# Scans over pairs of segments in the first unit, bias products moved behind the mean, two dt stages in banks of their own, the last store awaited later, and a new interleaving of the streams

## The chip, the cores and the metric

The program runs on the eight cores of one Trainium2 chip; each core computes one image of the batch of eight, and its experts' choice is looked at over the whole batch at the end. The metric is the device time in microseconds (us) of the slowest core. A run before took 665.54 us in the median of three (662.59 to 666.38).

## What is computed

Two residual layers over an image of 384 channels and 32 by 32 positions, which layer 0 reads as a sequence of 1024 tokens.

```python
# layer 0: x = x + L0(gn(x))
t = (t - mu) * rsqrt(var + 1e-5) * ln_w + ln_b
xm, z = split(t @ in_proj_w.T)                    # 768 channels each
xc = silu(causal conv of 3 taps over xm + conv_b)
dt, Bm, Cm = split(xc @ x_proj_w.T, [24, 40])     # 24 + 16 states + 16 states
dt = softplus(dt @ dt_proj_w.T + dt_proj_b)
h[t] = exp(dt * A) * h[t-1] + dt * xc * Bm        # 768 channels x 16 states
y = ((h * Cm).sum over states + xc * D) * silu(z)
t = gelu((y @ out_proj_w.T) @ mlp_w1.T + mlp_b1) @ mlp_w2.T + mlp_b2
# layer 1: x = x + L1(gn(x))
#   softmax gate over 4 experts, the best 2; every chosen expert is a two-layer ReLU MLP
```

## The kernel before

**Tiles and units.** Layer 0 takes the 1024 tokens of its image in three units of 256, 384 and 384 columns. In a unit the recurrence runs slot by slot: 32 slots (16 states for each half of the 768 channels), and in a slot three segments, one for each block of 128 channels. For a segment ScalarE writes the decay exp(dt*A) into one of three PSUM banks (`da`, banks 3 to 5; `scan_act`, L758), VectorE scans along the columns (`scan_dve`, L789, one instruction a segment) and writes the states to a ring `hh` of four slots. For a slot GpSimd multiplies the input dt*x by the row of B (`scan_pool`, L738; for slot 0 segment by segment, L726) into a ring `vv` of three slots. TensorE then transposes the states in chunks of 128 columns (`scan_pe`, L880, three transpositions a chunk, into banks 0 to 2), and each transposed chunk is weighted by C and summed into `yy` or `yq`: a chunk marked I is set by ScalarE (L811), M is a multiply-add on VectorE (`mac_dve`, L858), P is scaled by ScalarE (L832, L825) and added by GpSimd (L845). In unit 0 a slot has two chunks: of the 16 states the first chunk's kinds are IPMPMPPMPMPPMPMP, the second's IMMMMMMMMMMMMMMM. The letters with the numbers below, as M2c0, are a kind, its slot and its chunk.

**Two streams on each engine.** Beside this scan stream each engine has a dense stream. It holds, in the order of one list, the stages of three units at once: what follows the scan of the unit before (Y, O, M1, M2), the present unit's Z, and the next unit's preparation: group norm (GN), mean (MU, L1120 on TensorE and L1131 on VectorE), variance (VAR, L1140, L1151, L1159, L1162), normalisation (L1170), input projection (XM, L1190) with the convolution (L1206, L1218), projection to dt, B and C (XP, L1238, L1250), C transposed (CT, L1265), and the dt stages (DT0 to DT5: product L1295, softplus in three steps L1307, L1309, L1311, maximum and sum L1323, times x L1332). Dense products share two PSUM banks, 6 and 7. The order in which an engine issues the two streams is a string of digits for each engine, `WEAVE`: 1 takes the next piece of the dense stream, 0 the next operation of the scan stream (`woven`). All instructions of an engine run in that order.

**Ahead of unit 0** nothing can be scanned: the dense stream alone prepares unit 0. It also computes the bias that the layer norm's offset gives behind the projection, with one-column products (`bias_pe`, L1402) in three parts of 6, 12 and 18, and scales the weights (`scale_dve`, L1392). B's rows go through DRAM to all partitions (L1255, `rows_sync` L706).

**Behind unit 2** `finish` computes the rest of its MLP, and layer 1 follows. At its end three stores of 256 KB (L2209) write the second half of the image, and SyncE waits for them (L2211). Behind the block all engines read a flag from memory (`values_load`, L200) and branch on it (L208): where the batch as a whole lacks an expert the images are passed around, else a barrier ends the program.

## Time and profile before

| what | value |
|---|---|
| median of three runs | 665.54 us (662.59 to 666.38) |
| the profiled execution's own time | 664.76 us |
| its span (first to last instruction of the slowest core, core 0) | 662.6 us |
| spans of cores 1 to 7 | 660.3, 652.1, 650.2, 649.9, 648.0, 641.9, 648.4 us |
| mean granted TensorE clock of cores 0 to 7 | 0.873, 0.877, 0.929, 0.922, 0.919, 0.924, 0.917, 0.932 |
| busy on core 0: TensorE, its weight loads | 549.2 us (83%), 396.0 us (60%) |
| busy on core 0: VectorE, ScalarE, GpSimd | 481.1 us (73%), 408.2 us (62%), 326.8 us (49%) |
| unit 0, 1, 2 on core 0, from a unit's first scan to the next's | 110.4, 153.2, 144.5 us |

The busy shares are means over stages with different limits, so the table bounds nothing by itself; which engine bounds a stage is read from that stage. The own time is 2.2 us above the span. The granted clock is the share of TensorE's full 2.4 GHz that its records show.

### The profile page before, as it was taken

The page shows a single profiled execution, that of the slowest core. Times are in us where ns is not written, and L with a number is a line of the kernel's source. Part 1 is how long each engine was busy: PE and PEld are TensorE (multiplying, and loading weights), DVE is VectorE, ACT ScalarE, POOL GpSimd, SP SyncE. Part 2 cuts the span into 40 slices and gives each one's busy share as a digit, 9 for nine tenths or more (in the row PEclk, how much of TensorE's full clock was granted, in tenths as well). Part 3 has the DMA queues.
Part 4 walks back from the last instruction along what each step waited for, and adds up shares of the span by engine and source line. Part 5 has one row for each costly group of instructions (what it writes and reads, how often), then busy time and mean ns, then how long its engine had stood idle before and what let it go on. Part 6 is the DMA issues. An engine that isn't in the chain of part 4 may idle for free. (4 is left out here: it accounts for less than half of the span.)

```text
span 662.6 us, 7617 instructions; the slowest of 8 cores (641.9 to 662.6 us)
## 1 busy us (share of the span) xinstructions
PE 549.2 (83%) x2397; PEld 396.0 (60%) x2397; DVE 481.1 (73%) x767; ACT 408.2 (62%) x765; POOL 326.8 (49%) x211
## 2 busy tenths in 40 slices
PE   1896777876679887888689998999999879999994
PEld 1772444453446544566556555565669867878783
DVE  3242689779989998897999978799733456495931
ACT  0253865888787888994676899874235645434430
POOL 0001666579967997788898878789210000000000
PEclk9986588987599999998878888888888987999998
DMA  7502620035600000156510010001079200200101
GB/s 217 150 1 40 68 22 0 3 48 95 111 33 25 25 24 3 42 101 133 115 52 1 25 47 24 25 24 49 25 235 326 88 0 1 65 0 1 49 0 52
DMA packets 18214, 38.86 MB, mean 59 GB/s; under 512 B 2973, under 2 KB 10717, under 8 KB 17654
## 3 DMA queue, kind: packets, MB, share of 16 engines
q1 hardware_dynamic: 16256, 28.47, 19.0%
q10 hardware_dynamic: 1910, 9.84, 4.7%
q8 instruction: 20, 0.33, 0.2%
q14 instruction: 28, 0.23, 0.1%
HBM read 36.65 MB, written 1.65 MB: 58 GB/s over the span
## 5 line engine op out<-in xcount | busy, mean ns | idle before, releaser
L738 POOL TENSOR_TENSOR vv<-big,bb 128x1152 f32<-128x1152 f32 (+1 forms) x95 | 223.9, 2365 | 3.5 <-DMA bb<-b_rows 3.3
L789 DVE TENSOR_TENSOR_SCAN hh<-bank,hl,vv 128x384 f32<-128x384 f32 x192 | 187.7, 1003 | 2.3 <-POOL vv L738 1.2
L758 ACT ACTIVATE bank<-big,a_neg 128x384 f32<-128x384 f32 (+1 forms) x288 | 152.0, 542 | 58.9 <-DVE hh L789 57.5
L880 PE MATMUL bank<-ident,hh 128*128 128x128 f32 x768 | 145.8, 313 | 47.5 <-DVE hh L789 42.3
L880 PEld LDWEIGHTS bank<-ident,hh 128*128 128x128 f32 x768 | 105.4, 157 | 113.3 <-DVE hh L789 69.6
L858 DVE SCALAR_TENSOR_TENSOR yy<-bank,ct,yy 128x384 f32<-128x384 f32 x162 | 98.2, 606 | 32.8 <-PE bank L880 32.1
L845 POOL TENSOR_TENSOR yy<-yy,big 128x384 f32<-128x384 f32 x60 | 59.9, 999 | 54.1 <-ACT big L832 54.1
L789 DVE TENSOR_TENSOR_SCAN hh<-bank,vv 128x256 f32<-128x256 f32 x96 | 61.9, 676 | 5.5 <-ACT bank L758 3.2
L1053 PE MATMUL bank<-big,wring 128*128 128x256 f32 (+1 forms) x144 | 50.4, 479 | 2.8 <-DVE ct L1278 1.0
L1082 PE MATMUL bank<-hid,wring 128*128 128x256 f32 (+1 forms) x144 | 49.8, 486 | 2.1 <-DMA wring<-in_w_m 2.1
L832 ACT ACTIVATE big<-bank,ct 128x384 f32<-128x384 f32 x76 | 43.1, 567 | 12.1 <-PE bank L880 12.1
L1190 PE MATMUL bank<-xn,w_in 128*128 128x386 f32 (+1 forms) x108 | 39.3, 499 | 4.8 <-DVE xn L1170 2.3
L992 PE MATMUL bank<-xn,w_in 128*128 128x384 f32 (+1 forms) x108 | 39.6, 486 | 2.6 <-DVE xc L1218 2.3
L1082 PEld LDWEIGHTS bank<-hid,wring 128*128 128x128 f32 x144 | 28.4, 213 | 12.3 <-issue 7.9
L1053 PEld LDWEIGHTS bank<-big,wring 128*128 128x128 f32 x144 | 26.9, 207 | 12.3 <-issue 6.2
L726 POOL TENSOR_TENSOR vv<-big,bb 128x256 f32<-128x256 f32 x3 | 2.1, 726 | 63.0 <-DMA bb<-b_rows 62.6
L1848 PE MATMUL bank<-xg_hi,we_hi 128*128 128x512 f32 x72 | 29.2, 405 | 0.9 <-DVE xg_lo L1878 0.9
L1848 PE MATMUL bank<-hb_hi,we_hi 128*128 128x512 f32 x72 | 28.2, 392 | 1.8 <-DVE hb_lo L1971 1.8
L1190 PEld LDWEIGHTS bank<-xn,w_in 128*128 128x128 f32 x108 | 20.8, 210 | 14.5 <-DVE xc L1218 3.9
L845 POOL TENSOR_TENSOR yq<-yq,big 128x384 f32<-128x384 f32 x16 | 16.0, 1000 | 26.1 <-ACT big L832 26.1
L1850 PE MATMUL bank<-xg_hi,we_lo 128*128 128x512 f32 x72 | 28.8, 400 | 0.0
L1849 PE MATMUL bank<-xg_lo,we_hi 128*128 128x512 f32 x72 | 28.7, 399 | 0.0
(198 smaller groups left out, 921.6 us busy)
## 6 DMA issues: line engine op xcount, KB each, us to landing
wring<-in_w_m SPq DMA_DIRECT2D x24, 384.0 KB, 3.6
bb<-b_rows SPq DMA_DIRECT2D x6, 768.0 KB, 11.0
w_raw<-in_w_m SPq DMA_DIRECT2D x12, 384.0 KB, 6.9
big<-in_w_in ACTq DMA_DIRECT2D x1, 2304.0 KB, 9.6
big<-in_w1e ACTq DMA_DIRECT2D x1, 2304.0 KB, 17.5
big<-in_w2e ACTq DMA_DIRECT2D x1, 2304.0 KB, 24.2
xn<-in_x SPq DMA_DIRECT2D x2, 768.0 KB, 9.0
bb<-b_rows SPq DMA_DIRECT2D x3, 512.0 KB, 24.5
```

The lines of the kernel that those rows point to most:

```text
L738: product = eng.tensor_tensor(vs[:, K % NVV, :, 0:u.T], wu[:, js, 0:u.T], bb[:, n:n + 1, 0:u.T].to_broadcast([P, G3, u.T]), ALU.mult)
L758: e_da.inc_by(eng.activation(da_of(u, t), dt[:, j, 0:u.T], ACT.Exp, scale=a_neg[:, j, n:n + 1]))
L789: e_scan.inc_by(eng.tensor_tensor_scan(hh[:, K % NHH, i, 0:u.T], da_of(u, t), vs[:, K % NVV, i, 0:u.T], hl[:, n, j:j + 1] if u.n else 0.0, ...
L832: t_sc.inc_by(eng.activation(ys[:, i % NYS, :], ht_of(key)[:, 0:G3 * P], ACT.Copy, scale=c_col(u, c, n)), key)
L845: t_ad.inc_by(eng.tensor_tensor(y, y, ys[:, i % NYS, :], ALU.add), key)
L858: t_mac.inc_by(eng.scalar_tensor_tensor(out=y, in0=ht_of(key)[:, 0:G3 * P], scalar=c_col(u, c, n), in1=y, op0=ALU.mult, op1=ALU.add), key)
L880: ins = eng.transpose(ht_of(key)[:, i * P:(i + 1) * P], hh[:, (u.n * SLOTS + k) % NHH, i, c * P:(c + 1) * P], ident[:, :])
L992: ins = eng.matmul(out[:, q, :], w_in[:, k, DI + j * P:DI + (j + 1) * P], xn[:, k, w.xcols], start=(k == 0), stop=(k == KC - 1))
L1053: ins = eng.matmul(out[:, q, :], w[:, m % 2, k, :], tt[:, k, 0:u.T], start=(k == 0), stop=(k == KC - 1))
L1082: ins = eng.matmul(bank("M2", m)[:, 0:u.T], w[:, k % HH, :], hid[:, k, 0:u.T], start=(k == 0), stop=(k == KH - 1))
L1190: ins = eng.matmul(bank("XM", j)[:, 0:2 + v.T], w_in[:, k, j * P:(j + 1) * P], xn[:, k, v.t0:v.t0 + 2 + v.T], start=(k == 0), stop=(k == K ...
L1848: eng.matmul(bank, w[0], hi, start=start, stop=False)
```

## The change

- **Joined scans.** In unit 0 one scan instruction takes two segments of 256 columns, 512 in all: 48 scans where there were 96. A `da` bank holds the decays of both segments. So that the second segment starts from zero, its first decay is written as zero by a one-column ScalarE instruction in each of the three banks, once, and the second segment's exp leaves that column out (255 columns). Units 1 and 2 keep one scan a segment. The rings become flat: in unit 0 `vv` holds four slots and `hh` six, in units 1 and 2 three and four as before, over the same memory.
- **Decays ahead.** Three banks were three segments ahead; in unit 0 they are now six.
- **First dt stages.** DT1 and DT2 of unit 0 are computed in two of the `da` banks rather than in the dense bank that DT0 to DT2 shared.
- **Bias products.** The first mean goes ahead of the first part, the variance's product ahead of the second; VectorE scales the weights ahead of the centring rather than behind it.
- **Last store.** The wait for the three last stores moves from the end of the block to both sides of the branch.
- **Order.** All five strings of `WEAVE` are new; the list of dense stages is not.

```diff
-BIAS_BEFORE, BIAS_AFTER = {("MU", 0): 0}, {("MU", 0): 1, ("XM", KD - 1): 2}
+BIAS_BEFORE, BIAS_AFTER = {}, {("MU", 0): 0, ("VAR", 0): 1, ("XM", KD - 1): 2}
...
+JOINED = (2, 1, 1)
+V_SLOTS = (4, 3, 3)
+H_SLOTS = (6, 4, 4)
...
         with nc.If(lacking > 0):
+            nc.sync.wait_ge(sem("last_store"), 16 * KC)
...
         with nc.Else():
+            nc.sync.wait_ge(sem("last_store"), 16 * KC)
             nc.all_engine_barrier()
...
-            scanned(eng, u, G3 * (k - NVV) + G3 - 1)
+            if V_BEFORE[K] is not None:
+                m, q = divmod(V_BEFORE[K], SLOTS)
+                e_scan.wait(eng, ALL[m], G3 * q + G3 - 1)
...
+        def decays(eng, S):
+
+            m, t = SCANS[S]
+            u = ALL[m]
+            if u.joined > 1 and S - scan_no(u, 0) < NDA:
+                if S >= NDA:
+                    scan_done(eng, S - NDA)
+                starts = da[S % NDA][:, u.T:u.joined * u.T].rearrange(
+                    "p (j t) -> p j t", j=u.joined - 1)[:, :, 0]
+                eng.activation(starts, eps[:, 0:1].to_broadcast([P, u.joined - 1]), ACT.Copy,
+                               scale=0.0)
+            for i in range(u.joined):
+                scan_act(eng, u, t + i)
+                yield
...
+            whole = 0 if t % u.joined == 0 else 1
+            e_da.inc_by(eng.activation(da_of(u, t)[:, whole:], dt[:, j, whole:u.T], ACT.Exp,
                                        scale=a_neg[:, j, n:n + 1]))
...
+                    over = H_BEFORE[K]
+                    if over is not None:
+                        t_ht.wait(eng, (over // SLOTS, over % SLOTS, ALL[over // SLOTS].ch - 1))
...
             e_scan.inc_by(eng.tensor_tensor_scan(
-                hh[:, K % NHH, i, 0:u.T], da_of(u, t), vs[:, K % NVV, i, 0:u.T],
-                hl[:, n, j:j + 1] if u.n else 0.0, ALU.mult, ALU.add))
+                hh[:, ht0:ht0 + width], da[scan_no(u, t) % NDA][:, 0:width],
+                vv[:, vt0:vt0 + width], first, ALU.mult, ALU.add), u.joined)
...
+                delta = (da[s][:, 0:n * v.T].rearrange("p (i t) -> p i t", i=n)
+                         if first and s else packed("DT", s, v))
...
                 def pe(eng):
-                    bank_free(eng, units, "DT", s)
+                    if not (first and s):
+                        bank_free(eng, units, "DT", s)
...
-                between = {"MU": [scale_dve], "VAR": [bias_dve]}
+                between = {"GN": [scale_dve], "VAR": [bias_dve]}
...
-            eng.wait_ge(s_out, 16 * KC)
+            if tag:
+                eng.wait_ge(s_out, 16 * KC)
             eng.wait_ge(s_missing, 1)
```

The order fences below show rows as line, operation, result and sources, size, and how many follow each other. The changed file's lines differ: L1217, L1248, L1287, L1501, L886, L955, L977, L1179 and L1422 there are L1120, L1151, L1190, L1402, L789, L858, L880, L1082 and L1323 of before.

TensorE at the program's start, before: the group norm's products lie ahead of these rows, the input projection follows.

```order
L1402 MATMUL bank1<-ln_b,big 128x1 x6
L1120 MATMUL bank7<-xn,eps 128x256 x3
L1402 MATMUL bank1<-ln_b,big 128x1 x12
L1151 MATMUL bank6<-sq,eps 128x256 x3
L1190 MATMUL bank7<-xn,w_in 128x258 x3
```

The same place in the changed program:

```order
L1217 MATMUL bank7<-xn,eps 128x256 x3
L1501 MATMUL bank1<-ln_b,big 128x1 x6
L1248 MATMUL bank6<-sq,eps 128x256 x3
L1501 MATMUL bank1<-ln_b,big 128x1 x12
L1287 MATMUL bank7<-xn,w_in 128x258 x3
```

The mean moved ahead of the first six bias products, the variance ahead of the next twelve, and these now lie directly ahead of the input projection.

VectorE in unit 0, before, from the seventh scan on (a scan is printed as SCALAR_TENSOR_TENSOR with result hh; its source names the decay's bank; yy is a multiply-add, whose source names the bank of the transposed chunk):

```order
L789 SCALAR_TENSOR_TENSOR hh<-bank3,vv 128x256
L1323 SCALAR_TENSOR_TENSOR big<-bank7,sp 128x256
L858 SCALAR_TENSOR_TENSOR yy<-bank0,ct,yy 128x384
L789 SCALAR_TENSOR_TENSOR hh<-bank4,vv 128x256
L789 SCALAR_TENSOR_TENSOR hh<-bank5,vv 128x256
L789 SCALAR_TENSOR_TENSOR hh<-bank3,vv 128x256
L1323 SCALAR_TENSOR_TENSOR big<-bank6,sp 128x256
L858 SCALAR_TENSOR_TENSOR yy<-bank1,ct,yy 128x384
L789 SCALAR_TENSOR_TENSOR hh<-bank4,vv 128x256
L858 SCALAR_TENSOR_TENSOR yy<-bank2,ct,yy 128x384
L789 SCALAR_TENSOR_TENSOR hh<-bank5,vv 128x256
```

The changed program from the fourth joined scan on, which takes the seventh and eighth segment:

```order
L886 SCALAR_TENSOR_TENSOR hh<-bank3,vv 128x512
L955 SCALAR_TENSOR_TENSOR yy<-bank0,ct,yy 128x384
L886 SCALAR_TENSOR_TENSOR hh<-bank4,vv 128x512
L955 SCALAR_TENSOR_TENSOR yy<-bank1,ct,yy 128x384
L886 SCALAR_TENSOR_TENSOR hh<-bank5,vv 128x512
L955 SCALAR_TENSOR_TENSOR yy<-bank2,ct,yy 128x384
L1422 SCALAR_TENSOR_TENSOR big<-bank6,sp 128x256
L886 SCALAR_TENSOR_TENSOR hh<-bank3,vv 128x512
L955 SCALAR_TENSOR_TENSOR yy<-bank1,ct,yy 128x384
```

The joined scan into which slot 2 ends is the third row (bank 4), and M2c0 (bank 1) now stands right behind it; before, the scan of the next slot's first segment stood between (the fourth row of the first list from below, on bank 3, and L1323).

TensorE at the end of unit 2, before (L880 is the transpositions, L1082 the second MLP product of unit 1, the last row the last of its scan and dense streams):

```order
L880 MATMUL bank<-ident,hh 128x128 x9
L1082 MATMUL bank<-hid,wring 128x384 x4
L880 MATMUL bank<-ident,hh 128x128 x9
L1082 MATMUL bank<-hid,wring 128x384 x5
L880 MATMUL bank<-ident,hh 128x128 x9
L1082 MATMUL bank<-hid,wring 128x384 x5
L880 MATMUL bank<-ident,hh 128x128 x9
L1082 MATMUL bank<-hid,wring 128x384 x2
```

The changed program at the same place:

```order
L977 MATMUL bank<-ident,hh 128x128 x9
L1179 MATMUL bank<-hid,wring 128x384 x5
L977 MATMUL bank<-ident,hh 128x128 x9
L1179 MATMUL bank<-hid,wring 128x384 x3
L977 MATMUL bank<-ident,hh 128x128 x6
L1179 MATMUL bank<-hid,wring 128x384
L977 MATMUL bank<-ident,hh 128x128 x3
L1179 MATMUL bank<-hid,wring 128x384 x3
L977 MATMUL bank<-ident,hh 128x128 x9
L1179 MATMUL bank<-hid,wring 128x384 x12
```

Behind the last nine transpositions stand twelve products where there were two; between the last four groups of nine there are twelve (one of them within a group) where there were fourteen.

## Rows read from the trace of the kernel before

**Rows 1.** Busy time by stage, core 0: units 0 and 2.
```profile
core 0: us, PE busy (x) PEld busy (x) DVE busy (x) ACT busy (x) POOL busy (x), PEclk, DMA share, GB/s
64.69:175.13 110.44, 82.78 (x314) 49.70 (x313) 92.78 (x164) 83.27 (x192) 80.69 (x58) 0.79 0.31 43
...
328.32:472.77 144.45, 132.37 (x520) 85.24 (x521) 128.53 (x170) 107.55 (x179) 118.33 (x71) 0.80 0.12 34
```

**Rows 2.** VectorE's waits on core 0, 64 to 175 us: total us, times, longest.
```profile
DVE yy L858 <- PE bank L880: 6.3, 9, 2.6
DVE hh L789 <- ACT bank L758: 3.2, 2, 2.3
DVE xc L969 <- PE bank L956: 3.2, 2, 1.7
...
DVE hh L789 <- POOL vv L738: 2.3, 1, 2.3
```

**Rows 3.** Timeline, core 0, the last stores: start us, duration us, then queue and line.
```profile
650.88 4.36 SPq L2209 DMA_DIRECT2D out<-xn  x3
```

**Rows 4.** DMA issues of the last stores: count, KB each, us from issue to landing.
```profile
out<-xn SPq DMA_DIRECT2D x3, 256.0 KB, 2.0
```

**Rows 5.** Timeline, core 0, TensorE ahead of unit 0 (start, duration, idle before).
```profile
22.08 2.69 PE L1402 MATMUL bank<-ln_b,big 128*128 128x1 f32 x12 [1.12 <-PEq L542]
24.64 2.91 PE L1120 MATMUL bank<-xn,eps 128*128 128x256 f32 x6
27.34 3.13 PE L1402 MATMUL bank<-ln_b,big 128*128 128x1 f32 x24
...
30.33 1.71 PE L1151 MATMUL bank<-sq,eps 128*128 128x256 f32 x6
...
33.58 6.53 PE L1190 MATMUL bank<-xn,w_in 128*128 128x258 f32 x18 [1.53 <-DVE xn L1170]
```

**Rows 6.** Timeline, core 2, the twelve bias products of part 1.
```profile
28.51 5.12 PE L1402 MATMUL bank<-ln_b,big 128*128 128x1 f32 x24
```

**Rows 7.** Timeline, core 0, the first scan and its inputs.
```profile
63.08 1.41 POOL L726 TENSOR_TENSOR vv<-big,bb 128x256 f32<-128x256 f32 x2 [62.63 <-DMA bb<-b_rows]
...
64.69 0.68 DVE L789 TENSOR_TENSOR_SCAN hh<-bank,vv 128x256 f32<-128x256 f32 x1
...
67.09 5.34 POOL L738 TENSOR_TENSOR vv<-big,bb 128x768 f32<-128x768 f32 x3 [1.52 <-DMA bb<-b_rows]
```

**Rows 8.** VectorE's groups by form, core 0, whole span: busy us, mean ns, idle before.
```profile
L789 DVE TENSOR_TENSOR_SCAN hh<-bank,hl,vv 128x384 f32<-128x384 f32 x192 | 187.7, 1003 | 2.3 <-POOL vv L738 1.2 <-ACT bank L758 0.8
L858 DVE SCALAR_TENSOR_TENSOR yy<-bank,ct,yy 128x384 f32<-128x384 f32 x162 | 98.2, 606 | 32.8 <-PE bank L880 32.1
L789 DVE TENSOR_TENSOR_SCAN hh<-bank,vv 128x256 f32<-128x256 f32 x96 | 61.9, 676 | 5.5 <-ACT bank L758 3.2 <-POOL vv L738 2.3
...
L1323 DVE SCALAR_TENSOR_TENSOR big<-bank,sp 128x384 f32<-128x384 f32 x12 | 6.5, 544 | 1.2 <-ACT sp L1311 1.0
...
L1323 DVE SCALAR_TENSOR_TENSOR big<-bank,sp 128x256 f32<-128x256 f32 x6 | 2.5, 417 | 6.1 <-ACT sp L1311 6.1
```

**Rows 9.** Timeline, core 0, within unit 0.
```profile
122.92 0.68 DVE L789 TENSOR_TENSOR_SCAN hh<-bank,vv 128x256 f32<-128x256 f32 x1
...
123.66 0.33 PE L880 MATMUL bank<-ident,hh 128*128 128x128 f32 x1 [0.51 <-DVE hh L789]
...
128.10 2.42 DVE L789 TENSOR_TENSOR_SCAN hh<-bank,vv 128x256 f32<-128x256 f32 x4
```

**Rows 10.** Timeline, core 0, the end of unit 0.
```profile
174.53 0.68 DVE L789 TENSOR_TENSOR_SCAN hh<-bank,vv 128x256 f32<-128x256 f32 x1
...
176.49 0.62 DVE L858 SCALAR_TENSOR_TENSOR yy<-bank,ct,yy 128x384 f32<-128x384 f32 x1 [0.37 <-PE bank L880]
```

**Rows 11.** Timeline, core 0, TensorE at the end of unit 2.
```profile
469.91 4.12 PE L1082 MATMUL bank<-hid,wring 128*128 128x384 f32 x10
```

**Rows 12.** Busy time in unit 2, core 3, columns as in rows 1.
```profile
327.90:462.57 134.67, 115.51 (x522) 74.08 (x523) 127.25 (x170) 106.85 (x179) 117.70 (x70) 0.97 0.09 28
```

More of the change, by code:

```diff
@@ L748, in scan_act, with scan_done @@
+        def scan_done(eng, S):
+            m, t = SCANS[S]
+            e_scan.wait(eng, ALL[m], t + ALL[m].joined - 1)
         def scan_act(eng, u, t):
@@ L1313, in act @@
                     if v.n == 0 and s == holds("DT", G3 - 1):
-                        for t in range(AHEAD_DA):
-                            scan_act(eng, v, t)
-                            yield
+                        for S in range(NDA):
+                            yield from decays(eng, S)
                 def upper(eng):
@@ L1472, in act_scan @@
                         yield
[L1473 to L1477 removed]
+                    S = SCAN_ENDING.get(G3 * K + i)
+                    if S is not None and S + NDA < len(SCANS):
+                        yield from decays(eng, S + NDA)
                 if K < total - SLOTS:
```

128 lines of the change are left out of this document (88 added, 40 removed).

## The prediction

> **What bounds the kernel now.** I read the stages first, then the waits in the stage that the change works on, then single stretches. The chain of what ended last lies in layer 1 and says nothing of unit 0. In the stages [rows 1], look at which engine is nearest to full: in unit 0 VectorE is busy for 92.8 of 110.4 us, TensorE for 82.8 at a granted clock of 0.79, ScalarE for 83.3, GpSimd for 80.7. So VectorE bounds unit 0, and 17.6 us of it are neither scan nor anything else: its recorded waits, and the small gaps that no row names. In unit 2 on this core TensorE (132.4 of 144.5, clock 0.80) stands above VectorE (128.5). The waits of VectorE in unit 0 [rows 2] name four things that matter here: 6.3 us in nine waits of the multiply-adds for transposed chunks, 3.2 for the skip product, 3.2 in two waits of scans for decays, and 2.3 for the second slot's input product. Layer 1 and unit 1 keep their instructions; a new order can move them, but no stage of theirs gains or loses work.
>
> The sum is made against the profiled execution's own 664.76 us; the median is 0.78 above it, which is added at the end.
>
> **Last store, -1.7.** The third store's issue ends at 650.88 + 4.36 = 655.24 [rows 3]; it lands 2.0 behind its issue [rows 4], which lies a little ahead of that end; I take 656.9. All that the block's end waited for beyond 655.24 was this landing, so the branch can begin 1.7 us earlier. The moved wait costs nothing as long as reading the flag and branching take longer than 1.7 us; from 656.9 to the end of the span at 662.6 there are 5.7 us of it. Bounds 0 (the landing was hidden) and -2.0.
>
> **Bias products, -0.5.** Before, six products (12 rows, 2.69 us) stand ahead of the mean (2.91), and twelve (3.13) ahead of the variance (1.71); the projection begins at 33.58 [rows 5]. Now the mean can begin when its first operand is there, about 22.6 (0.5, a third of ScalarE's 1.58 us, behind 22.08), and ends at 25.5; six products lie beside VectorE's centring and the squares, the variance follows, and twelve products lie beside the logarithm, the exponential and the normalisation. If these twelve take 3.13 us the projection starts by 33.0; if they take 5.12, as on core 2 [rows 6], they are under way when the normalised columns are ready, and it starts at 36.3. Bounds -1.1 and +2.7; I take -0.5, as core 0 had the short rows and the long ones belong to a lower clock.
>
> **First dt stages, 0.** The three first stages no longer wait for each other's bank, which would bring the third chain forward by up to 2.9 us (some half of the 6.1 us that VectorE waits there for ScalarE [rows 8]). But the first input product starts only at 63.08, when B's rows land, and two of them take 1.41 [rows 7]. The joined first scan needs both: 64.5, against 64.69. Slot 1's product at 67.09 waits for B's next rows as before, 1.78 each, so the second slot's start does not move. Bounds 0 and -2.9.
>
> **Joined scans, -2.4.** A 256-column scan has no row of 512 beside it. In a run of four, 2.42 us for the first to last end with the last 0.68 long [rows 9], one follows another every 0.58. The 384-column scans (1003 ns) read their start from a tile, the 256-column ones (676) don't [rows 8]. The same two forms exist for another operation: 606 with a column operand, 544 without, at 384 columns; the operand costs 62. So 384 without it is 941, or 2.07 ns a column from 256, and 512 columns take 1.21 us. Issued with the same overlap (0.68 less 0.58) a joined scan takes a step of 1.11 where two took 1.16; -0.05 a pair, 48 pairs, -2.4. Bounds: with the uncorrected slope, 2.55 ns a column, 1.33 us and +3.5; with twice the slope of the plain operation at 256 and 384 columns (417 and 544, 0.99 ns), 1.18 us and -3.5. The 48 shortened exps and the three one-column writes of ScalarE are free: that engine has 27 us to spare in the unit [rows 1].
>
> A rule can be set beside the choice between these slopes. The Trainium skill, page "DVE: opcode table, instruction layouts, handler registers and perf-mode slots", section "Datapath and trigger behaviour", says that the built-in scan "runs at half throughput", and the page "VectorE: DVE Perf Modes" gives 0.96 GHz; two cycles a column would be 2.08 ns, an estimate, against 2.07 by the corrected rows and 2.55 by the plain ones. By that rule the pair saves only the fixed part, and the whole sum stays within 0.3 us of the one below; by the plain rows it would be 6 us higher.
>
> **Decays further ahead, -2.6.** Two waits for decays cost 3.2 [rows 2]; one of them is 2.3 long, where ScalarE runs a batch of silu with its table loads. Six segments ahead instead of three are three joined steps, about 3.3 us. That covers the long one and most of the other. Bounds 0 and -3.2.
>
> **Multiply-adds right behind their scan: -6.3 and +5.2.** The nine old waits (6.3) go, as none of these places is kept; the skip product's 3.2 stays, since its TensorE work does not change. In return a slot with an even number ends in the middle of a pair's run: its joined scan completes it, and the multiply-add of its first M chunk comes directly behind, as the order shows for M2c0. Fourteen slots have such a chunk. Six of them are a first chunk with nothing between (slots 2, 4, 14, 18, 20, 30): the last transposition starts 0.06 behind the scan's end (122.92 + 0.68) and takes 0.33 [rows 9], so with the step back to VectorE about 0.5 each, 3.0. Two (22, 26) need all six transpositions, 0.85 each with another 0.33, 1.7. Three are partly covered by a convolution step (0.5 together), three wholly. That is +5.2. Bounds: -9.5 for all waits for TensorE, 0 if equal new ones appear; the new ones 2 to 9.
>
> **Into unit 1, +0.7.** The flat ring of six slots overlaps unit 1's first slot, so that its first scan waits for the last transpositions of unit 0 and the copy of the last state. Before, that scan followed the last one of unit 0 at once. At this place the chunk's multiply-add began at 176.49, 1.28 behind the scan's end (174.53 + 0.68) [rows 10]; half of this is transposition. Bounds 0 and 1.
>
> **Unit 1, 0** (bounds -2 and +2): same instructions, and what the order shows are swaps of neighbours.
>
> **End of unit 2, +2.5.** Ten more products stand behind the last transpositions. A product is two rows, 4.12 / 5 = 0.82 us [rows 11], so 8.2 us of work come later. On core 0 TensorE is the fuller engine in unit 2 [rows 1], and what it does not do earlier shortens the unit by nearly as much; on core 3, clock 0.97, VectorE is (127.3 of 134.7, TensorE 115.5 [rows 12]), and the products come on top, less the last multiply-adds beside them. Since core 0 sets the time I take 2.5. Bounds 0 and +8.2.
>
> **The sum.** -1.7 - 0.5 - 2.4 - 2.6 - 6.3 + 5.2 + 0.7 + 2.5 = -5.1: 659.7 of the execution's own time, 660.4 with the 0.78.
>
> **The rivals.** *A, the forecast:* VectorE's unit 0 shortens, and little is given back. Own range 655.5 to 665.
>
> *B, the gain is paid back.* The new order keeps half of the old waits (3 of 6.3 go) and the new ones cost 9. For it: VectorE's step now is as long as the pair, and each transposition waits for a longer scan. Against it: the ring of six slots leaves TensorE more work in store. +3.3 and +3.8 on the sum: 667.5. The uncorrected scan slope alone (+5.9) gives 666.3 and is counted here.
>
> *C, slower: the multiply-adds behind a joined scan wait for the low clock.* Place: the fourteen even slots of unit 0. Price: 1.28 us as at the end of the unit [rows 10], where the clock was low, 14 x 1.28 = 17.9 in place of 5.2, +12.7: 673.1. It decides against the change once the mean of the fourteen is above (5.2 + 5.1) / 14 = 0.74 us, and makes it measurably slower above about 1.0. For it: the unit's clock of 0.79 [rows 1]. Against: the 0.33 of a transposition was measured in the same unit [rows 9].
>
> *D, a larger gain.* The skip product's waits go too (all 9.5 for TensorE) and the new waits cost 3.0: -3.2 and -2.2, 655.0. For it: TensorE is only 75% busy in the unit. Against: its rows are in a fixed order with the dense stream.
>
> **How the numbers follow.** Chances: A 0.48, B 0.23, C 0.15, D 0.14. A measurement of this kernel tells about 0.5% from no change, 662.2 to 668.9. Faster: D and about three quarters of A, 0.49. Same: the rest of A and most of B, 0.34. Slower: C and a little of B, 0.17. The range reaches from below D's 655.0, as the store and the dt stages could add to it, to B's 667.5: 652 to 667.5; outside lies C and a little of B and D, about 2 in 10.
>
> **What would show it.** Unit 0 on core 0, first scan to unit 1's first, at about 103 to 105 us for 110.4; 48 scans of 512 columns near 1.21 us; waits of VectorE for decays under 1 us; waits of the multiply-adds for transposed chunks in eight or so places of 0.5 to 0.9; the projection at about 33; the last store's landing no longer ahead of the branch, with a tail near 6 us for 7.7; TensorE some 10 us of products behind the last transpositions of unit 2. The prediction is wrong if the joined scan takes 1.3 us or more, if the multiply-adds behind it wait for more than 0.74 us on average, or if the end of unit 2 grows by all 8 us.

## The result and the profile after

The changed kernel takes 644.16 and 644.85 us; its ratio to the kernel before in that comparison (662.6 to 666.4 us) is 0.9703, interval 0.9649 to 0.9757: faster. In some executions of either kernel two or more cores run at a lower granted clock (0.78 to 0.90) and the time is longer, in that comparison in three of the changed kernel's five (651.9 to 665.0 us) and, as cores 0 and 1 of its profile show, in before, so that this ratio overstates the change; whole times below are of the other executions alone. With no core below 0.91, before takes 653.4 us in the median of 26 executions beside the experiments (651.6 to 657.6), and against that the changed kernel stands at 644.5 / 653.4 = 0.986. So about 9 us, 1.4%, belong to the change, where 5.1 had been forecast.

By stage, cores 2 to 7 of before (their clock 0.917 to 0.932) against all eight cores of after (0.926 to 0.942), means in us (differences taken before rounding):

| stage | before | after | difference | forecast |
|---|---|---|---|---|
| start to group norm's application | 22.0 | 21.8 | -0.2 | 0 |
| to the input projection | 14.0 | 12.4 | -1.7 | -0.5 |
| to the first scan | 30.5 | 29.6 | -0.9 | 0 |
| unit 0, first scan to unit 1's first | 109.1 | 107.7 | -1.4 | -5.4 |
| unit 1, to its last scan's end | 151.4 | 144.4 | -7.0 | 0 |
| unit 2 | 134.7 | 132.2 | -2.5 | } +2.5 |
| finish, to layer 1's expert products | 72.8 | 77.1 | +4.3 | |
| layer 1 | 106.2 | 105.8 | -0.4 | 0 |
| tail | 7.8 | 6.2 | -1.5 | -1.7 |
| span | 648.4 | 637.1 | -11.3 | -5.1 |

The slowest core fell by less than the mean, from 652.1 (core 2) to 642.3.

Core 4 had nearly the same clock in both traces, so it can be read line by line. Busy time by stage, columns as in [rows 1], before, unit 1:

```profile
175.20:327.70 152.50, 122.92 (x600) 88.31 (x600) 138.44 (x190) 123.29 (x235) 122.36 (x74) 0.96 0.28 60
```

The same core after, units 0, 1 and 2:

```profile
66.64:174.39 107.75, 73.76 (x314) 46.03 (x314) 89.89 (x114) 80.53 (x188) 81.73 (x58) 0.83 0.32 53
174.39:318.38 143.99, 120.15 (x596) 86.34 (x596) 137.50 (x188) 121.76 (x232) 119.28 (x73) 0.97 0.22 60
318.38:451.00 132.62, 111.72 (x504) 71.42 (x504) 125.74 (x167) 105.93 (x179) 117.91 (x70) 0.95 0.10 30
```

Unit 1 is 8.5 us shorter with nearly the same work (VectorE is busy for 137.5 us after 138.4): VectorE's idle time went from 14.1 to 6.5. Unit 0 lost work and no idle time: busy for 89.9 us after 92.8 on this core, idle for 17.9 after 16.0. Its waits on core 0 over unit 0 answer to [rows 2] (line, what it waited for, us in total, times, longest):

```profile
DVE yy L955 <- PE bank L977: 13.1, 16, 2.1
...
DVE hh L886 <- POOL vv L778: 3.1, 1, 3.1
...
DVE hh L886 <- PE bank L977: 1.0, 1, 1.0
```

The waits for decays and for the skip product are gone. Those of the multiply-adds for transposed chunks doubled, 6.3 to 13.1 us. The group of the joined scans, core 0, answers to [rows 8]:

```profile
L886 DVE TENSOR_TENSOR_SCAN hh<-bank,vv 128x512 f32<-128x512 f32 x48 | 57.7, 1211 | 8.3 <-POOL vv L764 3.4 <-POOL vv L778 3.1 <-issue 1.7
```

A joined scan takes 1211 ns.

The last stores after, core 0 (start, duration):

```profile
632.16 4.36 SPq L2308 DMA_DIRECT2D out<-xn  x3
```

Their issue ends at 636.52, at the same distance from the last VectorE instruction as in [rows 3], and the span ends 5.8 us behind it, where before it was 7.4.

### The profile page after: what moved, and what is told of

Same layout as the page of the kernel before. It is cut to its first block and busy times, and to the rows that moved or that the text cites. A ratio compares the mean times of both kernels' runs of the same rounds, so it can differ in the third digit from the quotient of the medians.

```text
span 642.3 us, 7584 instructions; the slowest of 8 cores (626.5 to 642.3 us)
## 1 busy us (share of the span) xinstructions
PE 520.1 (81%) x2397; PEld 381.9 (59%) x2397; DVE 476.0 (74%) x719; ACT 404.9 (63%) x768; POOL 326.6 (51%) x211
## 5 line engine op out<-in xcount | busy, mean ns | idle before, releaser
L778 POOL TENSOR_TENSOR vv<-big,bb 128x1152 f32<-128x1152 f32 (+1 forms) x95 | 224.4, 2368 | 3.5 <-DMA bb<-b_rows 3.4
L886 DVE TENSOR_TENSOR_SCAN hh<-bank,hl,vv 128x384 f32<-128x384 f32 x192 | 188.3, 1004 | 7.7 <-ACT bank L847 4.8
L977 PE MATMUL bank<-ident,hh 128*128 128x128 f32 x768 | 137.7, 301 | 64.4 <-DVE hh L886 56.1
L847 ACT ACTIVATE bank<-big,a_neg 128x384 f32<-128x384 f32 (+2 forms) x288 | 149.6, 539 | 50.1 <-DVE hh L886 49.6
L977 PEld LDWEIGHTS bank<-ident,hh 128*128 128x128 f32 x768 | 99.4, 152 | 125.9 <-DVE hh L886 77.6
L955 DVE SCALAR_TENSOR_TENSOR yy<-bank,ct,yy 128x384 f32<-128x384 f32 x162 | 97.5, 604 | 18.4 <-PE bank L977 18.1
L886 DVE TENSOR_TENSOR_SCAN hh<-bank,vv 128x512 f32<-128x512 f32 x48 | 57.7, 1211 | 8.3 <-POOL vv L764 3.4
L1150 PE MATMUL bank<-big,wring 128*128 128x256 f32 (+1 forms) x144 | 46.4, 449 | 2.0 <-DVE xc L1315 1.4
L1179 PE MATMUL bank<-hid,wring 128*128 128x256 f32 (+1 forms) x144 | 42.6, 434 | 0.0
L1287 PE MATMUL bank<-xn,w_in 128*128 128x386 f32 (+1 forms) x108 | 37.2, 480 | 3.1 <-DVE xc L1315 2.0
L1089 PE MATMUL bank<-xn,w_in 128*128 128x384 f32 (+1 forms) x108 | 36.1, 455 | 1.6 <-DVE xc L1315 1.6
L1179 PEld LDWEIGHTS bank<-hid,wring 128*128 128x128 f32 x144 | 25.7, 191 | 8.2 <-DVE xn L1189 0.2
L1947 PE MATMUL bank<-hb_hi,we_hi 128*128 128x512 f32 x72 | 28.2, 392 | 1.8 <-DVE hb_lo L2070 1.8
L1011 ACT ACT_TABLE_LOAD x22 | 28.2, 1283 | 0.4
L1949 PE MATMUL bank<-hb_hi,we_lo 128*128 128x512 f32 x72 | 28.0, 389 | 0.0
```

The lines of the kernel that those rows point to most:

```text
L778: product = eng.tensor_tensor(vs_of(u, G3 * k, G3), wu[:, js, 0:u.T], bb[:, n:n + 1, 0:u.T].to_broadcast([P, G3, u.T]), ALU.mult)
L847: e_da.inc_by(eng.activation(da_of(u, t)[:, whole:], dt[:, j, whole:u.T], ACT.Exp, scale=a_neg[:, j, n:n + 1]))
L886: e_scan.inc_by(eng.tensor_tensor_scan(hh[:, ht0:ht0 + width], da[scan_no(u, t) % NDA][:, 0:width], vv[:, vt0:vt0 + width], first, ALU.mul ...
L955: t_mac.inc_by(eng.scalar_tensor_tensor(out=y, in0=ht_of(key)[:, 0:G3 * P], scalar=c_col(u, c, n), in1=y, op0=ALU.mult, op1=ALU.add), key)
L977: ins = eng.transpose(ht_of(key)[:, i * P:(i + 1) * P], hh_of(u, G3 * k + i, 1)[:, 0, c * P:(c + 1) * P], ident[:, :])
L1150: ins = eng.matmul(out[:, q, :], w[:, m % 2, k, :], tt[:, k, 0:u.T], start=(k == 0), stop=(k == KC - 1))
```

## The experiments

In the diffs on order, B is a string of before, A the changed one, `u1`, `u2`, `s16`, `s18` the places in each where unit 1, unit 2, or slot 16 or 18 of unit 1 begins, one place for each engine. Stage times are means over the eight cores unless cores are named. The changed kernel itself was not run beside these, so that a microsecond or two of difference from its 644.5 us is not told.

**Where unit 1's 7 us come from: order or joining?** The first run has the new order from unit 1 on, and all else as before.

```diff
-WEAVE[e] = B[e]
+WEAVE[e] = B[e][:u1] + A[e][u1:]
```

> The kernel before, with the changed kernel's order of the streams from unit 1 on only; unit 0, scans, bias products and last store are those of before. Theory: the shorter unit 1 of the changed kernel (144.6 us for 151.5 to 152.7 on the cores with an undisturbed clock), the shorter unit 2 (132.3 for 134.6) and the longer finish (76.9 for 72.8 in the mean) all come from the order of the streams there, not from the joining: unit 1 at 144 to 146, unit 2 at 131.5 to 133, finish at 75 to 79, in all some 6 us (0.8 to 1%) below before. Rival: they come from what the joined unit 0 leaves behind (deeper rings, an engine further ahead): unit 1 stays at 151 to 153 and the time within 0.3% of before.

Unit 1 at 145.5 us, unit 2 at 131.8, finish at 78.4, as the theory has it; the time is 648.5 and 651.5 us, against 652.8 for before on the same chip: 1 to 4 us less, not 6. The reverse, the changed kernel with the old order from unit 1 on:

```diff
-WEAVE[e] = A[e]
+WEAVE[e] = A[e][:u1] + B[e][u1:]
```

> The changed kernel with the order of before from unit 1 on. Theory: unit 1 back at 151 to 153 us, unit 2 at 134 to 135, finish at 72 to 74; unit 0 as in the changed kernel (first scan to unit 1's first 105 to 109); in all about 5.5 us above the changed kernel. Rival: unit 1 stays near 145, within 1.5 us of the changed kernel.

Unit 1 back at 150.6, unit 2 at 134.4, finish at 70.8. The time is 646.25 (0.9888 of before, 0.9845 to 0.993), only some 2 us above the changed kernel, not 5.5. The theory holds for unit 1: the order from there on makes 5.9 of its 7.0 us alone, and where it is taken out 6.2 of them are gone. TensorE's clock does not explain them: cores 2 and 6 before were granted 0.97 in unit 1, as all cores after, and take 151.5 and 150.0 us. The remaining microsecond belongs to the rest of the change. The total shows what the sum had not: in the finish the old order is 6.3 us better, and that nearly pays for unit 1.

**Why unit 0 gained so little.** Where do its 13 us of waits come from? On core 4 they can be placed one by one. VectorE's scan and the multiply-adds behind it, and TensorE's transpositions between, at slot 4:

```profile
84.40 1.22 DVE L886 TENSOR_TENSOR_SCAN hh<-bank,vv 128x512 f32<-128x512 f32 x1
...
85.67 0.33 PE L977 MATMUL bank<-ident,hh 128*128 128x128 f32 x1 [2.96 <-DVE hh L886]
...
86.11 0.62 DVE L955 SCALAR_TENSOR_TENSOR yy<-bank,ct,yy 128x384 f32<-128x384 f32 x1 [0.49 <-PE bank L977]
```

The multiply-add starts 0.49 us behind the scan that ends its slot: nothing stands between, as the order had shown. Nine such waits (slots 2, 4, 14, 18, 20, 30 at 0.49 to 0.65, slots 22, 24, 26 at 0.73 to 0.82) make 5.6 us, for a forecast of 5.2. The rest, 6.5 us in five places, are of another kind: products of the dense stream stand just ahead of the transpositions. At slot 14's second chunk:

```profile
120.31 1.21 DVE L886 TENSOR_TENSOR_SCAN hh<-bank,vv 128x512 f32<-128x512 f32 x1
...
121.55 2.24 PE L1335 MATMUL bank<-xc,w_xp 128*56 128x384 f32 x4 [1.44 <-ACT big L1105]
...
123.72 0.90 PE L977 MATMUL bank<-ident,hh 128*128 128x128 f32 x3
...
124.73 0.62 DVE L955 SCALAR_TENSOR_TENSOR yy<-bank,ct,yy 128x384 f32<-128x384 f32 x1 [3.20 <-PE bank L977]
```

Here TensorE waits 1.44 us for ScalarE's L1105 and then computes two products of the dense stream (four rows, the projection of x to dt, B and C) ahead of the transpositions. That is the kind of the three longest of the nine waits before (4.7 of the 6.3 us); it is still there, at other places.

To test the first kind, each joined scan is issued as two:

```diff
-            e_scan.inc_by(eng.tensor_tensor_scan(
-                hh[:, ht0:ht0 + width], da[scan_no(u, t) % NDA][:, 0:width],
-                vv[:, vt0:vt0 + width], first, ALU.mult, ALU.add), u.joined)
+            for s in range(u.joined):
+                at, hs, vs_ = s * u.T, hh_of(u, t + s, 1)[:, 0, :], vs_of(u, t + s, 1)[:, 0, :]
+                e_scan.inc_by(eng.tensor_tensor_scan(
+                    hs, da[scan_no(u, t) % NDA][:, at:at + u.T], vs_, first, ALU.mult, ALU.add))
```

> The changed kernel with each joined scan issued as two scans of 256 columns in the same place, same banks, rings and order. Theory: the multiply-adds wait in unit 0 because their transposed chunk hangs on a scan of 1.21 us directly ahead; with two scans the slot ends 0.6 us earlier, so the waits for transposed chunks fall by 6 to 9 us while 48 scans more cost 2.4 to 4: unit 0 shorter by 3 to 6 us. Rival: the waits come from TensorE's own order, they stay, and unit 0 is longer by 2.4 to 4 us.

Unit 0 takes 104.5 for 107.7 us; the waits on core 4 fall from 12.1 to 7.4, by less than the 6 forecast. The time is 643.74 (0.9852 of before, 0.9805 to 0.9898), level with the changed kernel. So in this order the joined instruction itself lengthens unit 0 by some 3 us: the slot's end comes 0.6 us later and the multiply-add hangs on it. The other cure keeps the joined scan and moves the multiply-adds of even slots behind the next one:

```diff
+                    if v and v.joined > 1 and q % 2 == 0:
+                        now = todo[i - 1:i] if 0 < i < G3 - 1 else todo[i - 1:] if i else []
+                    else:
+                        now = todo[i:i + 1] if i < G3 - 1 else todo[i:]
-                    for c in todo[i:i + 1] if i < G3 - 1 else todo[i:]:
+                    for c in now:
```

> The changed kernel with the multiply-adds of the slots with an even number in unit 0 moved behind the next joined scan, one place later on VectorE alone. Theory: the waits of the multiply-adds for transposed chunks in unit 0 fall from about 10 to under 4 us, unit 0 is shorter by 4 to 8 us. Rival: with the banks of transposed chunks held longer, TensorE waits for them and VectorE's wait moves to the next scans and chunks: unit 0 within 1.5 us of the changed kernel, or longer.

Unit 0 takes 102.5 us, 5.2 less, and 640.46 in all (0.9829, 0.975 to 0.9907). Its waits on core 4, where the changed kernel's multiply-adds had 12.1 us in 14 waits (the last line is the first scan's, ahead of the unit):

```profile
DVE hh L886 <- POOL vv L778: 5.4, 2, 3.8
DVE yy L955 <- PE bank L977: 4.1, 4, 2.7
DVE hh L886 <- POOL vv L764: 3.7, 1, 3.7
```

The theory holds for the waits. Two things are given back: 2.8 us more of waits for input products (L778), and unit 1 takes 145.6 rather than 144.4.

The 5.2 us are not all shown to be the edit's, though. Unit 0's time goes with the clock that TensorE was granted in it: over the cores of this run from 105.6 us at 0.82 to 101.0 at 0.89, and the mean is 0.86 where the changed kernel's was 0.82. At 0.82 to 0.83 four cores of the changed kernel take 104.5 to 109.2 us (106.9 in the mean) and two of this run 105.6 and 103.8, some 2 us less. For the run with two scans four cores of each at 0.80 to 0.82 leave 2.4 of its 3.2. Whether the clock is higher because TensorE waits less or by itself is not told.

Both cures together were to price the joining where the multiply-adds have cover:

```diff
+ the edit of the run with two scans, and that of the run with later multiply-adds
```

> The changed kernel with the even slots' multiply-adds one place later and each joined scan issued as two of 256 columns: against the run that only has the multiply-adds later (unit 0 at 102.5 us in the mean), this prices the joining alone where nothing waits for it. Theory: the joining saves 0.05 us a pair, so unit 0 is 2.4 us longer (104.5 to 105.5). Rival: two scans let the transpositions begin earlier and that is worth as much: unit 0 at 102 to 103.

Unit 0 takes 105.2 us, 2.8 more than with joined scans, as forecast. That does not price the joining, as the clock differs again: 0.82 in the mean for 0.86, and on core 4, at 0.80, the multiply-adds wait for 9.0 us. Two cores at 0.87, core 2 with two scans and core 4 with the joined one, unit 0 by window, columns as in [rows 1]:

```profile
57.15:158.37 101.22, 72.75 (x314) 45.25 (x314) 91.33 (x162) 81.90 (x193) 80.54 (x58) 0.87 0.24 55
```

```profile
65.71:167.52 101.81, 69.18 (x314) 44.84 (x314) 89.62 (x115) 80.20 (x188) 80.47 (x58) 0.87 0.34 56
```

At a like clock the unit is not longer with two scans. What is shown is VectorE's own work in it, 91.6 us with two scans and 89.6 with the joined one in the means over the cores: 2.0 us for the 48 pairs.

**Into unit 1.** On each core after, unit 1's first scan begins 1.48 us behind the end of unit 0's last, where before it began at once.

```profile
172.59 1.22 DVE L886 TENSOR_TENSOR_SCAN hh<-bank,vv 128x512 f32<-128x512 f32 x1
...
173.72 0.59 DVE L955 SCALAR_TENSOR_TENSOR yy<-bank,ct,yy 128x384 f32<-128x384 f32 x1
...
173.86 1.33 PE L977 MATMUL bank<-ident,hh 128*128 128x128 f32 x5 [1.06 <-DVE hh L886]
...
175.28 1.02 DVE L886 TENSOR_TENSOR_SCAN hh<-bank,hl,vv 128x384 f32<-128x384 f32 x1 [0.97 <-PE bank L977]
```

It waits for the last transpositions, as the ring's overlap says. Turning unit 0's ring by four places takes the overlap to older slots:

```diff
-H_TURNS = (0, 0, 0)
+H_TURNS = (4, 0, 0)
```

> The changed kernel with unit 0's states turned by four places in their ring, so that unit 1's first slot overlaps slots 26 and 27 of unit 0 and not its last two. Theory: the 1.5 us between the end of unit 0's last scan and unit 1's first (which begins as that one ends in the kernel before) is the wait for the last transpositions and goes: gap below 0.2 us, first scan to unit 1's first shorter by 1.3 to 1.5, total 1 to 1.5 below the changed kernel. Rival: the first scan of unit 1 waits for something else at the same point (its decay or its input product): gap stays above 1 us.

The gap falls to 0.43 us and unit 0 to 105.95, but unit 1 rises from 144.4 to 145.6, and the time is 645.03 (0.9857, 0.981 to 0.9905): nothing won, where 1 to 1.5 us had been expected. The wait was the ring's, but unit 1 gives 1.2 us of it back, as far as the rows tell because what the wait had covered comes up as waits of its own: on core 4 the skip product now waits for 0.9 us and a dt stage for 1.5 rather than 0.7.

**The end of unit 2.** After, core 0, transpositions, VectorE's last steps and the products that the new order leaves for the end:

```profile
452.01 1.37 PE L977 MATMUL bank<-ident,hh 128*128 128x128 f32 x9
...
453.36 8.01 PE L1179 MATMUL bank<-hid,wring 128*128 128x384 f32 x24
...
454.28 0.55 DVE L1194 BATCH_NORM_STATS2 st<-xn 128x6 f32<-128x384 f32 x1
...
461.41 0.62 DVE L1189 SCALAR_TENSOR_TENSOR xn<-bank,b,xn 128x384 f32<-128x384 f32 x1 [6.58 <-PE bank L1179]
```

Eight microseconds of products, in which VectorE waits for 6.6. The changed kernel with the old order in unit 2 alone:

```diff
-WEAVE[e] = A[e]
+WEAVE[e] = A[e][:u2] + B[e][u2:]
```

> The changed kernel with the order of before from unit 2's first slot on (unit 1 keeps the new order). Theory: the products now behind the last transpositions of unit 2 lengthen the finish by more than they shorten the unit: unit 2 at 134.5 (from 132.2), finish at 71 to 72 (from 77), in all about 4 us below the changed kernel; unit 1 stays at 144 to 145. Rival: the two cancel, within 1 us.

Unit 2 at 135.0, finish at 71.2, unit 1 unchanged at 144.4; 640.68 (0.979, 0.975 to 0.983), some 4 us below the changed kernel, as the theory had it. The same place now, core 4:

```profile
452.62 1.14 DVE L955 SCALAR_TENSOR_TENSOR yy<-bank,ct,yy 128x384 f32<-128x384 f32 x2 [0.79 <-PE bank L977]
...
452.68 1.46 PE L1179 MATMUL bank<-hid,wring 128*128 128x384 f32 x4
...
454.17 0.62 DVE L1189 SCALAR_TENSOR_TENSOR xn<-bank,b,xn 128x384 f32<-128x384 f32 x1 [0.41 <-PE bank L1179]
```

**A version that beats both.** The three edits together, and the two without the turned ring:

```diff
+ later multiply-adds, H_TURNS = (4, 0, 0), and the old order from unit 2 on
```

> The changed kernel with the multiply-adds of even slots one joined scan later, the ring of states turned by four places, and the order of before in unit 2. Theory: the three gains are in different stages and add up: unit 0 at 101 us in the mean (from 107.7), unit 1 144 to 146, unit 2 134.5, finish 71 to 72: 634 to 636 us, 8 to 10 below the changed kernel. Rival: what one stage gains is lost in the next, since the dense work of unit 1 then lies against an earlier scan: 638 or more.

```diff
+ later multiply-adds and the old order from unit 2 on
```

> The changed kernel with the multiply-adds of even slots one joined scan later and the order of before in unit 2, and without the turned ring. Theory: the turned ring gave nothing at the end, since unit 1 lost what it gained; so this is level with the run of all three (638.2 in the median): 636 to 639. Rival: the ring's 1.1 us counts beside the other two: 639 to 641.

The first takes 638.17 us in the median (0.9755 of before, 0.9719 to 0.979), the second 637.3 to 641.6 in five executions (0.9769, 0.975 to 0.9789). The two agree within their intervals, so the turned ring is worth nothing that shows. Nor do the edits add up, as the first theory had it (634 to 636): the multiply-adds and the order in unit 2 give some 4 us each alone and 5 to 6 together, with unit 1 at 146.0 and 145.5 us where it was 144.4.

**Which part of the new order shortens unit 1?** Waits of VectorE in unit 1, core 4, before:

```profile
DVE yy L858 <- PE bank L880: 8.0, 13, 2.0
DVE big L1323 <- ACT sp L1311: 1.6, 3, 0.7
DVE xn L1131 <- PE bank L1120: 1.5, 1, 1.5
DVE xc L969 <- PE bank L956: 1.5, 3, 0.9
...
```

and after:

```profile
DVE yy L955 <- PE bank L977: 2.7, 5, 0.7
DVE hh L886 <- ACT bank L847: 2.5, 7, 0.7
DVE hh L886 <- PE bank L977: 1.0, 1, 1.0
...
```

At every long wait of the first line before, dense products stand ahead of the slot's transpositions; and in the new order TensorE takes its dense pieces later in the first third of the unit, up to nine pieces. The longest of them, before:

```profile
248.78 0.99 DVE L789 TENSOR_TENSOR_SCAN hh<-bank,hl,vv 128x384 f32<-128x384 f32 x1
...
250.05 0.85 PE L1238 MATMUL bank<-xc,w_xp 128*56 128x384 f32 x2 [1.74 <-ACT big L1008]
...
250.83 1.20 PE L880 MATMUL bank<-ident,hh 128*128 128x128 f32 x9
...
251.81 0.62 DVE L858 SCALAR_TENSOR_TENSOR yy<-bank,ct,yy 128x384 f32<-128x384 f32 x1 [2.04 <-PE bank L880]
```

TensorE waits for ScalarE's L1008, which reads a dense bank, before it computes the projection, and nine transpositions stand behind that. So the simplest theory is that those products are in the wrong place on TensorE. Exchanges on that engine alone, in the kernel before:

```diff
-'pe': ...1110...        # dense pieces, then the chunk's transpositions
+'pe': ...0111...        # at the chunks of ten waits of unit 1
```

> The kernel before with TensorE's order alone changed at ten places of unit 1: the dense products that stood directly ahead of the transpositions of a chunk for which a multiply-add waited by 0.35 to 2.0 us (7.2 us together on core 4) now stand directly behind them. Theory: in unit 1 the multiply-adds wait because dense products stand ahead of their transpositions, so those waits go and unit 1 falls from 151.5 or more to 145 to 148 us. Rival: the products are needed as early, or the next chunk waits in their place: unit 1 stays above 150.

Unit 1 stays at 151.2 us, as the rival has it. The multiply-adds' waits fell from 7.2 to 5.0 us on core 3, and the normalisation's rose from 0.2 to 1.4. For the two longest waits the exchange changed nothing, though, as their products stand ahead of the slot's first chunk, and the one that waits is the second. So these were moved as well, behind both chunks:

```diff
-'pe': ...1111110[0]...   # [0]: the chunk that is waited for
+'pe': ...0[0]111111...   # at the two longest waits, beside the eight above
```

> In the run before of this kind two of the ten exchanges changed nothing: for the two longest waits of unit 1 (2.0 and 1.1 us) the products stand ahead of the slot's first chunk, not of the second. Here these two runs of six and seven products also go behind the slot's second chunk, so that all ten waits (7.2 us on core 4) have lost the products ahead of them, on TensorE alone, in the kernel before. Theory of misplaced products: the two long waits go and unit 1 falls by 2 to 4 us from 151.2. Rival: other engines wait for those products in turn, and unit 1 stays within 1 us of 151.2.

Now the two long waits are gone, and unit 1 takes 160.0 us on core 4 (160.0 to 164.5 on the six cores with a granted clock of 0.92 to 0.94 in it):

```profile
DVE hh L789 <- ACT bank L758: 7.0, 2, 6.8
DVE yy L858 <- PE bank L880: 3.9, 7, 1.2
DVE xn L1092 <- PE bank L1082: 3.4, 2, 3.2
```

For 2.0 us of a chunk's wait a scan now waits 6.8 us for its decay. The place, core 4:

```profile
249.62 5.09 PE L992 MATMUL bank<-xn,w_in 128*128 128x384 f32 x10
...
251.92 0.58 ACT L1008 ACTIVATE big<-bank,b_in 128x384 f32<-128x384 f32 x1 [2.18 <-PE bank L992]
...
254.80 0.58 ACT L1008 ACTIVATE big<-bank,b_in 128x384 f32<-128x384 f32 x1 [2.30 <-PE bank L992]
...
256.70 1.09 ACT L758 ACTIVATE bank<-big,a_neg 128x384 f32<-128x384 f32 x2
...
257.31 1.02 DVE L789 TENSOR_TENSOR_SCAN hh<-bank,hl,vv 128x384 f32<-128x384 f32 x1 [6.81 <-ACT bank L758]
```

ScalarE's next dense pieces (L1008) take the results of the products that were put off, and the decays (L758) stand behind them in ScalarE's order. A lower clock adds to it: from 249.6 to 257.3 us the granted clock is 0.78, and the ten rows of L992 take 5.09 us where they took 3.39 before, at 1.00. So moving products on TensorE alone shifts the wait to ScalarE's pieces, which would have to move with them. The rival holds, and more than it said. Eighteen such exchanges in the run with three edits:

```diff
+ the same exchange at 18 chunks of units 0 to 2
```

> The run with all three edits, and on TensorE the same exchange at 18 places of units 0 to 2 where a multiply-add still waited (15 us together on core 4). Theory: a third to a half of these waits goes in each unit, 5 to 8 us in all, 629 to 633 us. Rival: the next chunks wait instead, and GpSimd, at 118 of 132 us in unit 2, becomes the bound: within 2 us of the run with three edits (638.2 in the median, 636.6 in the profiled execution).

Unit 1 rose from 146.0 to 146.7, unit 0 from 102.3 to 106.4 (at a granted clock of 0.80 in it, where it had been 0.86), and the time was 641.7 us in one execution. Nothing won.

So the new order counts as a set, over all engines. In which stretch? Its first and second half, each in the kernel before:

```diff
-WEAVE[e] = B[e]
+WEAVE[e] = B[e][:u1] + A[e][u1:s16] + B[e][s16:]
```

> The kernel before with the changed order, on all four engines, in slots 0 to 15 of unit 1 alone; the rest is in the order of before (six products of TensorE that the new order leaves for later come at once at the border). The gain of unit 1 with the new order throughout was 6 us (145.5 for 151.2 to 152). Theory: the gain is a sum of many small waits, spread over the unit: about 2 to 3.5 us of it here (148 to 150). Rival: it is made in the first third, where TensorE takes its dense products up to nine pieces later: 145.5 to 147.

```diff
-WEAVE[e] = B[e]
+WEAVE[e] = B[e][:s16] + A[e][s16:u2] + B[e][u2:]
```

> The kernel before with the changed order in slots 16 to 31 of unit 1 alone. Theory: 2 to 3.5 us of the 6 (148 to 150). Rival: nothing (151 to 152), if the gain is made in the first third.

With the first half unit 1 stays at 151.8: it is 2.9 us ahead at slot 16, and loses all of it at the border, where six products come at once. That says nothing of the order itself. With the second half it takes 148.7 to 150.4 us on the six cores whose clock in it was 0.95 or 0.96, as the theory has it. At slot 18 both orders stand level on TensorE, and a split there has no such border:

```diff
-WEAVE[e] = B[e]
+WEAVE[e] = B[e][:u1] + A[e][u1:s18] + B[e][s18:]
```

> The kernel before with the changed order in slots 0 to 17 of unit 1 on all four engines. At slot 18 both orders have issued the same pieces on TensorE, so nothing is put in between at the border. Theory: the gain of 6 us is spread: 2 to 3.5 us here, kept to the end (unit 1 at 148 to 150). Rival: what is gained up to slot 14 is deferred dense work and is given back by slot 18: 151 to 152.

```diff
-WEAVE[e] = B[e]
+WEAVE[e] = B[e][:s18] + A[e][s18:u2] + B[e][u2:]
```

> The kernel before with the changed order from slot 18 of unit 1 to its end on all four engines. Theory: the other part, 2 to 4 us (148 to 150). Rival, if the first part is given back: nearly all 6 us here (145.5 to 147).

149.4 and 149.3 us in the means (the cores of the second run spread from 147.8 to 152.0), 2.0 and 2.1 less than 151.4. The first run, 651.4 us, stands at 0.9963 of before (0.9948 to 0.9977). So the gain is spread over the unit, 4.1 of the 5.9 us in the two parts; the spread of the cores leaves open whether the remaining 1.8 needs both. Which exchanges make the gain stays open, too: those tried on TensorE alone do not.

## Why the prediction was wrong, step by step

660.4 us were forecast and 644.5 came. The sign was right and the size was not, and most of the miss is not of the change: of the 15.9 us, 12.1 lie in the base and 3.8 in the sum, -5.1 forecast and about -9 measured. In the sum two steps failed most, in opposite directions, and a third made up for part of the second.

**The base, "The sum is made against the profiled execution's own 664.76 us".** That took the clock of cores 0 and 1 for the kernel's time. Unit 2 takes 144.4 us on core 0, at a granted clock of 0.80 [rows 1], and 134.6 to 134.8 on cores 2 to 7, at 0.96 to 0.97. With no core below 0.91 before takes 653.4 us, not 665.5. The prediction had read both clocks (0.80 and 0.97 [rows 12]) and used them for the end of unit 2 alone.

**Unit 1, "0 (bounds -2 and +2): same instructions, and what the order shows are swaps of neighbours".** Of the sum's steps this failed most: -7.0. The order showed more than swaps: in the first third TensorE's dense pieces stand up to nine places later against the scans. What hid this was the way of counting. The unit was judged by its work, which is the same, and not by the 14 us that VectorE is idle in it, which any new order can take or double. The two runs with exchanged orders show that the order makes some 6 us of it, and the run with all ten exchanges on TensorE that the same unit can as well become 7.5 us longer (152.5 to 160.0 on core 4).

**"The nine old waits (6.3) go, as none of these places is kept".** The places went and the waits did not. The same kind of wait, dense products ahead of a chunk's transpositions, came back at five other places with 6.5 us on core 4, where the old ones had been 5.8. A wait that a fixed order makes is not removed by a new order as such; one has to look in the new order for the next place of its kind. With this term at nothing unit 0 would have stood at +0.9, not at -5.4; it measured -1.4, and on core 0 the unit takes 109.0 us, not the 103 to 105 that were to show the forecast.

**"The skip product's 3.2 stays, since its TensorE work does not change".** It went (3.2 us on core 0, 2.6 on core 4); which part of the change took it was not tried apart. Rival D had it so, but not D's other half, new waits of only 3.0. With -3.2 for it unit 0 stands at -2.3, near the -1.4.

**Joined scans, -2.4.** The instruction's price was right: 1.21 us for 512 columns, as worked out by taking the column operand off, and 2.0 us less work of VectorE for the 48 pairs. That the unit becomes shorter by it is not shown. Between 256 columns (676 ns [rows 8]) and 512 the slope is (1211 - 676) / 256 = 2.09 ns. By the Trainium skill, page "DVE: opcode table, instruction layouts, handler registers and perf-mode slots", section "Datapath and trigger behaviour", with the clock of page "VectorE: DVE Perf Modes", section "Specifications", it would be 2.08, an estimate; the trace agrees with its 2.09. The uncorrected 2.55 is refuted.

**Multiply-adds behind their scan, +5.2.** Right in place and size: nine waits, 5.6 us. Rival C's 1.28 us each did not come: 0.62 in the mean of the nine, 0.40 over its fourteen places.

**Decays further ahead, -2.6.** No wait for decays is left in unit 0, so the 3.2 went, the bound of -3.2. Whether the six banks or the new order took them was not tried apart.

**Into unit 1, +0.7.** The cause was right, the size 1.5, outside the bounds of 0 and 1. As the ring's run shows it costs nothing in the end, since unit 1 is as much longer without it.

**Bias products, -0.5.** Measured -1.7 in the mean, beyond the bound of -1.1, and +1.9 on core 0, for which the sum was made. What decides is whether the twelve products of part 1 take 5.12 us or about 3, and that is the clock's (last section). Where they took 5.12 the projection starts 14.7 to 15.6 us behind the group norm before and 13.5 after; on the other cores 11.5 to 12.3 before and 9.0 to 11.3 after. So the new order is the better at either. Core 0 had the short rows before and the long ones after; its projection began at 35.8, for 36.3 in the prediction's sum for that case.

**First dt stages, 0.** The mechanism held: on each core after, the first scan waits for the first input product, by 0.7 to 4.1 us. Measured -0.9, within the bounds.

**End of unit 2, +2.5.** Measured -2.5 + 4.3 = +1.8. The mechanism was right, though the exchange is not forced: with the old order in unit 2 alone some 4 us come back. That +2.5 came near is in part luck, as it was chosen between two bounds for core 0's low clock.

**Last store, -1.7.** Measured -1.5 in the mean, with the cover as described.

## What to carry to other kernels

When engines issue two streams in a fixed interleaving, the idle time of the bounding engine in each stage is what a new interleaving can take, in stages whose instructions are unchanged too: bound its effect by that idle time, not by the work. When two instructions are joined, whatever waited for the first now waits for both; look for the consumer that stands directly behind, and move it one place. Products left for behind the last step of a stage lie bare in the next one; a stage that became shorter is to be read together with the one behind it. And a stage's time is to be compared at a like granted clock, before a forecast is summed on it and after.

## What was unexpected of the hardware

The prediction put the long bias products down to a lower clock, and the granted clock that the views print does not show it. After, core 0 and core 6, timeline:

```profile
30.85 5.12 PE L1501 MATMUL bank<-ln_b,big 128*128 128x1 f32 x24
```

```profile
28.74 2.73 PE L1501 MATMUL bank<-ln_b,big 128*128 128x1 f32 x24
```

and the stretches around them by window, columns as in [rows 1], core 0 and core 6:

```profile
30.85:35.97 5.12, 5.12 (x26) 5.12 (x24) 1.08 (x3) 0.86 (x2) 0.00 (x0) 1.00 0.01 3
```

```profile
29.00:32.00 3.00, 3.00 (x26) 2.94 (x26) 1.54 (x7) 0.81 (x2) 0.00 (x0) 1.00 0.00 0
```

The granted clock reads 1.00 in both, and the same 24 rows take 213 ns each on the one and 114 on the other. But the trace holds the clock as records, each with a start, and a stretch that no record covers is printed as 1.00. On core 0 after, the first record begins at 39.1 us, behind these rows; on core 6 at 26.5, ahead of them. The rows follow it throughout: over the eight cores of before and after, in parts 0 and 1 and from a part's second row on, the 357 rows that end ahead of their core's first record take some 213 ns each, and the 148 that begin behind it some 112, without exception. On core 0 before, the record begins within part 1, at 28.2 us, and there the rows change (TensorE's columns alone, its weight loads second):

```profile
27.34:28.20 0.86, 0.86 (x5) 0.86 (x5) 1.00 0.00 0
28.20:30.47 2.27, 2.27 (x20) 2.18 (x20) 1.00 0.00 0
```

So the prediction's reason holds, as far as rows can tell: the ratio of 1.9 is near that of the two levels, 2.4 and 1.2 GHz, though the level ahead of the first record stands in no record. What brings the first rise is open: TensorE was busy for 7.84 of the 7.85 us ahead of the long rows on core 0 and had no record, and for all of the 6.00 us from 23 to 29 on core 6, where the record begins among them. Between core 0, with 13.5 us from the group norm to the projection, and core 6, with 9.0, this is up to 4.5 us of the stage.
